# A Mamba-plus-experts kernel: the depthwise convolution moved to products with diagonal matrices

**Profiler page.** The page is one execution under the profiler, slowest core; times in us unless marked ns, Lnnn a source line. Parts: engine busy times, 40 slices in busy tenths (PEclk is TensorE's granted clock), DMA queues, the critical chain, the costliest instruction groups (busy, mean ns, idle before and its releaser), DMA issues.

```text
span 4779.7 us, 86718 instructions
## 1 busy us (share of the span) xinstructions
PE 4062.4 (85%) x24732; PEld 3124.3 (65%) x24732; DVE 4570.1 (96%) x6439; ACT 2605.7 (55%) x4022; POOL 2753.1 (58%) x3986
## 2 busy tenths in 40 slices
PE   4888888888888888888888888888888888888888
PEld 2566666666666666666666666666666666666666
DVE  2999999999999999999999999999999999999999
ACT  3655555555555555555555555555555555555553
POOL 3556656556556566565665565665655655656643
PEclk7999999999999999999999999999999999999999
DMA  1000000000000000000000000000000000000000
GB/s 46 5 10 6 8 8 10 10 6 10 6 10 10 11 6 7 9 10 10 6 10 6 11 10 10 6 8 8 10 10 6 10 6 10 10 11 6 8 3 10
DMA packets 44207, 44.58 MB, mean 9 GB/s; under 512 B 6969, under 2 KB 43330, under 8 KB 43634
## 3 DMA queue, kind: packets, MB, share of 16 engines
q1 hardware_dynamic: 43634, 37.97, 2.5%
HBM read 21.18 MB, written 16.78 MB: 8 GB/s over the span
## 4 chain that ended last, share of the span: by engine, by line
PE 51%; DVE 26%; issue 18%; DVEq 2%; ACT 2%; POOL 1%; SPq 0%; DMA 0%; ACTq 0%; POOLq 0%
PE ps_s L1016 20%; PE ps_x L1120 12%; PE ps_h L1130 11%; DVE h L943 10%; DVE yT L959 8%; PE ps_f L1016 6%; DVE acc L930 4%; ACT dA L749 1%; DVE wide L909 1%; PE ps_f L1074 1%; DVE yT L955 1%; DVE dt L897 1%; PE ps_s L1093 1%; DVEq L943 0%; DVEq L941 0%
## 5 line engine op out<-in xcount | busy, mean ns | idle before, releaser
L943 DVE TENSOR_TENSOR_SCAN h<-dA,state,ps_x 128x512 f32<-128x512 f32 x2048 | 2598.6, 1269 | 111.5 <-PE ps_x L1120 71.7
L591 POOL TENSOR_SCALAR xb<-duT,bc 128x512 f32<-128x512 f32 x2048 | 1407.7, 693 | 1190.1 <-PE ps_x L1120 1179.6
L749 ACT ACTIVATE dA<-dt,A 128x512 f32<-128x512 f32 x2048 | 1421.5, 714 | 438.7 <-DVE h L943 435.4
L1130 PE MATMUL ps_h<-ident,h 128*128 128x128 f32 x8192 | 1277.3, 279 | 291.2 <-DVE h L943 286.2
L959 DVE SCALAR_TENSOR_TENSOR yT<-ps_h,bc,yT 128x512 f32<-128x512 f32 x1920 | 1387.5, 723 | 0.2
L1120 PE MATMUL ps_x<-ident,xb 128*128 128x128 f32 x8192 | 1266.1, 278 | 94.0 <-DVE h L943 84.3
L1120 PEld LDWEIGHTS ps_x<-ident,xb 128*128 128x128 f32 x8192 | 1012.1, 143 | 413.8 <-DVE h L943 166.0
L1130 PEld LDWEIGHTS ps_h<-ident,h 128*128 128x128 f32 x8192 | 952.1, 143 | 405.7 <-DVE h L943 371.7
L1016 PE MATMUL ps_s<-w_exp,xnT 128*128 128x512 f32 x3072 | 978.0, 426 | 177.9 <-DVE acc L930 134.8
L1016 PEld LDWEIGHTS ps_s<-w_exp,xnT 128*128 128x128 f32 x3072 | 499.5, 189 | 454.8 <-DVE acc L930 186.2
L573 POOL TENSOR_TENSOR u<-u,dt 128x512 f32<-128x512 f32 x384 | 490.0, 1276 | 2.0 <-POOL u L567 0.2
(11 more groups left out here) (118 smaller groups left out, 3530.9 us busy)
## 6 DMA issues: line engine op xcount, KB each, us to landing
xin<-in_L_attn_x_dram SPq DMA_DIRECT2D x32, 512.0 KB, 3.8
out_dram<-acc SPq DMA_DIRECT2D x128, 128.0 KB, 1.7
xb<-in_L_attn_in_proj_w_dram SPq DMA_DIRECT2D x1, 1024.0 KB
yT<-in_L_ffn_We_dram SPq DMA_DIRECT2D x1, 1024.0 KB
u<-in_L_ffn_We_dram SPq DMA_DIRECT2D x1, 1024.0 KB
xb<-in_L_attn_fc_w_dram SPq DMA_DIRECT2D x2, 256.0 KB
xb<-n_L_attn_out_proj_w_dram SPq DMA_DIRECT2D x1, 512.0 KB
dA<-in_L_attn_x_proj_w_dram SPq DMA_DIRECT2D x1, 96.0 KB
```

The costliest lines, as they stand in the source:

```text
L591: pool.tensor_scalar(xb[:, n % 2, t, :], duT[:, ck.part, t, :], bc[:, ck.part, t, R + n:R + n + 1], 1.0, ALU.mult, ALU.mult).then_inc(xb_r ...
L749: act.activation(dA[:, k, :], dt[:, ck.part, k, :], ACT.Exp, scale=A[:, k, n:n + 1]).then_inc(dA_ready, 1)
L943: dve.tensor_tensor_scan(h[:, n % 2, k, :], dA[:, k, :], ps_x[q % 2][:], state[:, slot_before(ck), n, k:k + 1], ALU.mult, ALU.add).then_in ...
L1130: last = pe.transpose(ps_h[t % 2][:, k * P:(k + 1) * P], h[:, n % 2, k, t * P:(t + 1) * P], ident[:])
```

**Old kernel.**

| what | value |
|---|---|
| time, median of 3 runs | 4795.73 us (4789.92 to 4801.56) |
| the profiled execution: span | 4779.7 us |
| PE busy | 4062.4 us, 85% |
| DVE busy | 4570.1 us, 96% |
| ACT busy | 2605.7 us, 55% |
| POOL busy | 2753.1 us, 58% |
| scan, DVE L943, x2048 | 2598.6 us, one 1269 ns |
| add to `yT`, DVE L959, x1920 | 1387.5 us, one 723 ns |
| tap added, POOL L573, x384 | 490.0 us, one 1276 ns |
| tap scaled, ACT L700, x384 | 272.2 us, one 710 ns |
| DVE scan idle for PE's `ps_x` | 71.7 us in 162 waits |

**Reference program.**

```python
xn = _layernorm(x, axis=-1)
h = xn @ fc1_w.T + fc1_b
xc, z = jnp.split(h @ in_proj_w.T, 2, axis=-1)                  # 512 channels each
xp = jnp.pad(xc, ((0, 0), (d_conv - 1, 0), (0, 0)))              # d_conv = 4
u = sum((xp[:, w:w + L, :] * conv_w[:, w] for w in range(d_conv))) + conv_b
u = _silu(u)
dt_low, Bm, Cm = jnp.split(u @ x_proj_w.T, [dt_rank, dt_rank + d_state], axis=-1)
dt = softplus(dt_low @ dt_proj_w.T + dt_proj_b)
# for each time step t, 512 channels x 16 states:
#   state = exp(dt * A) * state + (dt * u) * B ;  y = sum over states of state * C
y = (y + u * D) * _silu(z)
out = x + (y @ out_proj_w.T) @ fc2_w.T + fc2_b + top2_of_8_experts(xn)
```

**Modification.** For each of 4 groups of channels and 4 taps, a 128 x 128 matrix with the tap's weights on its diagonal is made once, on POOL, before the loop. The convolution of a group is then four float32 products of 128 x 512 that accumulate in one `ps_f` bank, in two parts that are put in two steps; ACT evicts the bank to `u` and adds the bias. The scaled copies on ACT and the adds on POOL are gone. Some neighbouring jobs of PE move by a step or two. `duT` has one buffer instead of two, which makes room for the matrices; its eviction waits, tile by tile, until the last use of the previous chunk's tile.

```diff
-Q_XC = ((6, 7), (8, 9), (14, 15), (18, 19))
-Q_LOGIT = (10, 11)
-Q_LOGIT_TURN = (14,)
+Q_XC = ((6, 7), (8, 9), (16, 17), (18, 19))
+Q_CONV = ((10, 11), (13, 14), (20, 21), (22, 23))
+Q_LOGIT = (11, 12)
+Q_LOGIT_TURN = (15,)
...
-Q_CONV = (10, 14, 18, 23)
...
+        cw_diag = sb("cw_diag", [P, DT, TAPS, P])
...
-        duT = sb("duT", [P, 2, TB, DI])
+        duT = sb("duT", [P, TB, DI])
...
+            for k, w in product(range(DT), range(TAPS)):
+                pool.tensor_scalar(cw_diag[:, k, w, :], ident[:], cw[:, k, w:w + 1], 1.0, ALU.mult, ALU.mult).then_inc(consts_set, 1)
...
-                if w == 0:
...
-                    pool.tensor_scalar(u[:, f.part, k, :], xc[:, k % 2, 0:CT], cw[:, k, 0:1], cb[:, k:k + 1],
-                                       ALU.mult, ALU.add).then_inc(conv_chain, 1)
-                else:
...
-                    pool.tensor_tensor(u[:, f.part, k, :], u[:, f.part, k, :], dt[:, f.part, i % DT, :], ALU.add).then_inc(conv_chain, 1)
...
+                    if q == Q_CONV[k][-1] + 1:
+                        bank = take(f, (CONV, k))
...
-                        act.activation(dt[:, f.part, i % DT, :], xc[:, k % 2, w:w + CT], ACT.Identity,
-                                       scale=cw[:, k, w:w + 1]).then_inc(taps_ready, 1)
+                        act.activation(u[:, f.part, k, :], bank[:], ACT.Identity, bias=cb[:, k:k + 1]).then_inc(conv_ready, 1)
...
-                        if k == 0:
-
-                            wait(act, xb_ready, f.count(NSTATE * TB, -NSTATE * TB))
-                        act.copy(duT[:, f.part, k, :], bank[:]).then_inc(duT_ready, 1)
+                        wait(act, xb_ready, f.count(NSTATE * TB, k + 1 - TB))
+                        act.copy(duT[:, k, :], bank[:]).then_inc(duT_ready, 1)
...
+                elif kind == CONV:
+                    if part == 0:
+                        pe.wait_ge(xc_ready, f.count(DT, k + 1))
+                        pe.wait_ge(hist_set, f.count(DT, k + 1))
+                    for w in ((0, 1), (2, 3))[part]:
+                        last = mm(bank[:], cw_diag[:, k, w, :], xc[:, k % 2, w:w + CT], w, TAPS)
```

More of the change, by code:

```diff
@@ L64 @@
 Q_XB0 = 60
-XNT, LOGIT, LOGIT_TURN, XC, XDBL, BC, DELTA, DUT = "xnT", "logit", "logit_turn", "xc", "xd", "bc", "dt", "duT"
+XNT, LOGIT, LOGIT_TURN, XC, CONV, XDBL, BC, DELTA, DUT = "xnT", "logit", "logit_turn", "xc", "conv", "xd", "bc", "dt", "duT"
 GT, YG, OUT, Z, MOE = "gT", "yg", "out", "z", "moe"
@@ L79, in numbered @@
     return {(kind, k): at for k, at in enumerate(places)}
-FRONT_PLACES = {**numbered(XNT, Q_XNT), **numbered(XC, Q_XC), (LOGIT, 0): Q_LOGIT,
+FRONT_PLACES = {**numbered(XNT, Q_XNT), **numbered(XC, Q_XC), **numbered(CONV, Q_CONV), (LOGIT, 0): Q_LOGIT,
                 (LOGIT_TURN, 0): Q_LOGIT_TURN, (XDBL, 0): Q_XD, (BC, 0): Q_BC,
@@ L246, in mamba_moe_kernel @@
         z_ready = sem("z_ready")
-        taps_ready = sem("taps_ready")
-        conv_chain = sem("conv_chain")
+        conv_ready = sem("conv_ready")
         xnL_ready = sem("xnL_ready")
@@ L280, in mamba_moe_kernel @@
         N_LOADS = 15 + KT + TB
-        N_CONSTS = 5 + NE + 1 + 1
+        N_CONSTS = 5 + NE + 1 + 1 + DT * TAPS
         def turn_in(m, half):
@@ L358, in moe_added_before @@
             return moe_added_at(ck, i, 0) if j else moe_added_at(ck, i - TB, 1)
-        N_TAP = DT * (TAPS - 1)
-        N_CONV = DT * TAPS
         N_NORM = 4 + TB
@@ L380, in front_taken @@
             return {
-                XNT: (xnL_ready, f.count(KT, k + 1)), XC: (xc_ready, f.count(DT, k + 1)),
+                XNT: (xnL_ready, f.count(KT, k + 1)), XC: (xc_ready, f.count(DT, k + 1)), CONV: (conv_ready, f.count(DT, k + 1)),
                 LOGIT: (logit_ready, f.count(1, 1)), LOGIT_TURN: (gate_chain, f.count(N_GATE, 1)), XDBL: (xd_ready, f.count(1, 1)),
@@ L537, in norm @@
                     t = part - 3
-                    wait(pool, taps_ready, f.count(N_TAP))
-                    wait(pool, conv_chain, f.count(N_CONV))
+                    wait(pool, conv_ready, f.count(DT))
                     wait(pool, hist_saved, f.count(DT))
@@ L548, in clamp @@
                 pool.wait_ge(v_ready, f.count(DT, k + 1))
-                pool.wait_ge(conv_chain, f.count(N_CONV, N_CONV))
+                if k == 0:
+                    wait(pool, dA_ready, f.count(STEPS, -STEPS))
                 apart(pool, passed)
@@ L556, in times_u @@
                 pool.tensor_tensor(wide[:, k, :], dt[:, f.part, k, :], u[:, f.part, k, :], ALU.mult).then_inc(du_ready, 1)
-            def convolve(f, k, w):
-                if w == 0:
-                    pool.wait_ge(hist_set, f.count(DT, k + 1))
-                    if k == 0:
-                        wait(pool, yd_ready, f.count(TB, -TB))
-                    pool.wait_ge(xc_ready, f.count(DT, k + 1))
-                    apart(pool, passed)
-                    pool.tensor_scalar(u[:, f.part, k, :], xc[:, k % 2, 0:CT], cw[:, k, 0:1], cb[:, k:k + 1],
-                                       ALU.mult, ALU.add).then_inc(conv_chain, 1)
-                else:
-                    i = k * (TAPS - 1) + w - 1
-                    pool.wait_ge(taps_ready, f.count(N_TAP, i + 1))
-                    pool.wait_ge(conv_chain, f.count(N_CONV, k * TAPS + w))
-                    pool.tensor_tensor(u[:, f.part, k, :], u[:, f.part, k, :], dt[:, f.part, i % DT, :], ALU.add).then_inc(conv_chain, 1)
             def gate_y(b, t):
@@ L590, in scale_b @@
                     apart(pool, passed)
-                pool.tensor_scalar(xb[:, n % 2, t, :], duT[:, ck.part, t, :], bc[:, ck.part, t, R + n:R + n + 1],
+                pool.tensor_scalar(xb[:, n % 2, t, :], duT[:, t, :], bc[:, ck.part, t, R + n:R + n + 1],
                                    1.0, ALU.mult, ALU.mult).then_inc(xb_ready, 1)
@@ L633, in steps @@
                         for k in range(DT):
-                            if 0 <= q - Q_CONV[k] < TAPS:
-                                convolve(f, k, q - Q_CONV[k])
                             if q == Q_MIN[k]:
@@ L681, in front @@
                         if k >= 2:
-                            act.wait_ge(conv_chain, f.count(N_CONV, TAPS * (k - 2) + 1))
+                            act.wait_ge(front_filled, f.count(NF, FRONT_AT[(CONV, k - 2)] + 1))
                             act.wait_ge(hist_saved, f.count(DT, k - 1))
-                            act.wait_ge(taps_ready, f.count(N_TAP, (TAPS - 1) * (k - 1)))
                         act.activation(xc[:, k % 2, HIST:], bank[:], ACT.Identity, bias=b_xz[:, k:k + 1]).then_inc(xc_ready, 1)
-                    if q == Q_CONV[k] - 1:
-                        act.wait_ge(xc_ready, f.count(DT, k + 1))
-                        act.wait_ge(hist_set, f.count(DT, k + 1))
+                    if q == Q_CONV[k][-1] + 1:
+                        bank = take(f, (CONV, k))
                         if k == 0:
[L692 to L699, removed]
-                        act.activation(dt[:, f.part, i % DT, :], xc[:, k % 2, w:w + CT], ACT.Identity,
-                                       scale=cw[:, k, w:w + 1]).then_inc(taps_ready, 1)
+                            wait(act, yd_ready, f.count(TB, -TB))
+                        act.activation(u[:, f.part, k, :], bank[:], ACT.Identity, bias=cb[:, k:k + 1]).then_inc(conv_ready, 1)
                 if q == Q_LOGIT[-1] + 1:
@@ L705, in front @@
                 if q == Q_SILU:
-                    act.wait_ge(conv_chain, f.count(N_CONV, N_CONV))
+                    act.wait_ge(conv_ready, f.count(DT, DT))
                     act.activation(u[:, f.part, :, :], u[:, f.part, :, :], ACT.Silu).then_inc(u_ready, 1)
@@ L885, in front @@
                         else:
-                            dve.wait_ge(conv_chain, f.count(N_CONV, TAPS * (k - 2) + 1))
-                            dve.wait_ge(taps_ready, f.count(N_TAP, (TAPS - 1) * (k - 1)))
+                            dve.wait_ge(front_filled, f.count(NF, FRONT_AT[(CONV, k - 2)] + 1))
                         wait(dve, hist_saved, f.count(DT, max(k - 1, 0)))
```

**Effect.** Slower: a run takes 5.5% more time than it did.

The changed kernel takes 5059.03 us (5052.65 to 5063.07, 4 runs) against 4793.55 us for the kernel before beside it: 1.0547 times as long, with a 95% interval of 1.0532 to 1.0561. That is slower by 265 us. The forecast was 5010 us, in a range of 4915 to 5095.

A forecast was written before the change was run, and what follows sets the result against it. The prediction took DVE, busy 96%, to bound the kernel, with PE nearly as full in steps 8 to 24. 31 chunks at about 6.8 us, 211 us, plus 4 us of setup gave 5010 us, range 4915 to 5095.

The forecast's parts named there:

- PE is nearly as full as DVE there, and can't run ahead: Steps 8 to 24: PE has some 4 us to give against 13.8 us added, and works ahead at most about a step.
- The loss in steps 8 to 24: Walking through these steps with the new product costs gives 43.3 us against 35.9 in the trace, 7.4 us more a chunk.
- The relief of DVE's short instructions: Steps 8 to 24: short DVE instructions slowed beside POOL's adds get quicker; mostly hidden by new waits, about 1 us a chunk gained.
- Scalings on ACT and adds on POOL are off the path: The removed 12 scalings of 0.71 us on ACT and 12 adds of 1.28 us on POOL are both off the path.
- The single buffer of the scan input costs nothing: duT, read to its end by step 59 and rewritten from step 58 tile by tile, should cost nothing.
- The matrices cost 4 us before the loop: Making the 16 diagonal matrices adds some 4 us of setup before the loop.
- 31 chunks of about 6.8 us each: The 31 chunks with a next front each lose about 6.8 us, 211 us in all.
- The strongest way to the other side: Short DVE instructions lose long cases (about 95 us), PE's earlier slack absorbs most products, time 4740 us; chance of faster 0.06.

**Why the prediction was right in its range and direction, and where it was off.**

**The main cause of the measured outcome is TensorE's capacity in steps 8 to 23 of each chunk.** A chunk of 512 rows takes 64 steps, each with one scan and one add on VectorE (DVE). The change puts 13.8 us of float32 products a chunk (16 at 0.86 us) on TensorE (PE) within these 16 steps. Some 4.6 us of that were hidden, and 9.13 us a chunk come back as waits of DVE. Shown by: PE busy 43.42 of 43.61 us in that stretch while DVE, the bound engine before, is busy 33.96; with half of the products left out the kernel took 4856.1 us (1.0158 times the kernel before), with three quarters left out 4770.77 us (0.9978), all other parts of the change in place.

**PE is nearly as full as DVE there, and can't run ahead: right.** The forecast set the 13.8 us against about 4 us of idle time of PE. A quarter of the products (3.4 us) was free and the second quarter already cost 2.7 us a chunk, so the room was between the two. The 4 us were read from a window of 40 us that reaches 4.5 us past the start of step 24; over steps 8 to 23 PE's records leave 2.9 us idle in the mean. And PE does not bring idle time over from elsewhere: in steps 0 to 7 it is idle for 5.1 us before and after the change alike.

**The loss in steps 8 to 24 was forecast as 7.4 us a chunk; it was 9.3 us up to step 24: the mis-sized term.** The forecast walked through the steps, came to 43.3 us, and took off the 35.9 us that one chunk of before had taken. Both numbers were short of the mean over 30 chunks, 44.0 and 34.8 us. The base brought 1.1 of the 1.9 us: in the kernel before the stretch takes 33.5 us in 16 of the 30 chunks and 35.9 to 36.6 us in the other 14, nearly in turn, and the instance was one of the long ones. It is not the clock that makes them long: the first of these windows (columns: stretch, length, busy of PE, PEld, DVE, ACT and POOL, granted clock, DMA) is long with the full clock granted. DVE is busy 36.03 us in it with 52 instructions, against 33.11 us with 53 in the short one.

```profile
424.53:461.02 36.49, 31.71 (x198) 24.25 (x196) 36.03 (x52) 18.90 (x30) 29.15 (x38) 1.00 0.03 9
570.48:603.95 33.47, 31.05 (x198) 24.44 (x196) 33.11 (x53) 18.68 (x30) 28.64 (x38) 1.00 0.03 10
2467.61:2503.52 35.91, 32.83 (x198) 25.71 (x196) 35.11 (x52) 18.91 (x30) 28.01 (x36) 0.95 0.03 9
```

The other 0.7 us, at the end of the walk, are mostly TensorE's clock. In 19 of the 30 stretches of the changed kernel the granted clock was 1.00 throughout, the upper of its two levels, and they take 43.3 to 43.6 us, as the walk had it. In the other 11 it was 0.96 to 0.97, thus for a part of the time at the lower level, with PE busy all the while; these take 44.9 to 45.2 us, like this one:

```profile
1369.39:1414.62 45.23, 45.04 (x228) 31.62 (x226) 34.06 (x52) 14.75 (x24) 14.61 (x25) 0.96 0.02 7
```

That is 1.6 us for each of the 11, some 18 us of the whole loss. The kernel before has the lower level in 13 of its 30 stretches, but there DVE is the full engine: the long window at 1.00 above (36.5 us) is as long as those at 0.95.

**The relief of DVE's short instructions was forecast as 1 us a chunk; about 0.8 us shows in single steps.** The mechanism was there. The gate instruction that took 940 ns on average takes 182 ns now, and DVE is busy 39 us less in all. Three steps came out shorter by more than 0.1 us: step 9 by 0.13, step 17 by 0.30 and step 24 by 0.33 us. The first two are already inside the 9.3 us, so only 0.31 us is seen outside, in steps 24 to 31. The rest stands in steps where DVE now waits for PE, where its time only turned into more waiting. That POOL's adds were behind the long cases shows within the trace of before: the product of two tiles of 32 columns (`gw` and `prio`) ran 16 times beside such an add and took 1.08 to 1.30 us, and 16 times without one and took 0.17 to 0.18 us. When slowed, it ended with the add:

```profile
2493.43 1.27 POOL L573 TENSOR_TENSOR u<-u,dt 128x512 f32<-128x512 f32 x1
2493.62 1.12 DVE L850 TENSOR_TENSOR gw<-gw,prio 128x32 f32<-128x32 f32 x1
```

The Trainium skill, "GPSIMD Engine Reference", section "1. Specifications", says that GpSimd shares its SBUF interfaces with VectorE and contends with VectorE's instructions that have two SBUF inputs or run in a two-port mode. The trace agrees for the two-input case: that product has two SBUF inputs, while the scan, which has one input in PSUM, took 1269 ns with the adds and 1273 ns without. The copy of three columns that took 1.30 us has one input, and no run here shows its mode.

**Scalings on ACT and adds on POOL are off the path: right.** 155 and 557 us of their busy time went, and apart from the three steps above, where DVE's own instructions became shorter, no step got shorter by more than 0.04 us. No run took the scalings and the adds away singly.

**The single buffer of the scan input costs nothing: right.** Steps 56 to 63 differ by 0.01 us in sum.

**The matrices cost 4 us before the loop: the start came 7.0 us later.** 16 instructions on POOL took 5.6 us instead of 4, and PE waited 32.1 instead of 26.5 us for them. The other 1.4 us are not pinned down; the products of the first convolution, which also stand before the loop, weigh there, as the first scan starts 9.8 us earlier when half of the products are left out.

**31 chunks of about 6.8 us each: 30 pay, 9.13 us each.** The first chunk, which has the products but no output products of a previous chunk beside them, is only 0.7 us longer. The 6.8 us do not follow from the forecast's own terms either: 7.4 us less 1 us is 6.4 us a chunk, which would have given 4998 us instead of 5010. By terms: 30 times 9.13 instead of 31 times 6.8, that is 63 us more, and 3 us of start.

**The strongest way to the other side, that PE's slack absorbs the products: no.** That needed slack of PE in the steps around, and there is little in reach. When the products were spread over 16 steps instead of 8, one product a step, the kernel still took 5006.35 us (1.0433 times the kernel before).

**What to carry to other kernels.**

An engine with 85% busy time over the span can be full in the stretch where work is added. Compare the new work with the idle time of that engine in that stretch, and expect the excess to come back nearly one for one: here 6.9 us of products removed gave 6.5 us a chunk. Work is moved well only from an engine that waits less to one that waits more in the same stretch; here 12 adds a chunk were taken off POOL, which had time, and 16 products given to PE, which had room for about 4. And take the base of such a sum from the mean of many repetitions, not from one.

**What the runs showed that I had not expected.**

- A wait's name can be wrong by coincidence, a hundred times in one trace: 106.9 us were put down to ScalarE's decay factors, and moving its evictions left the time as it was (5057.6 against 5059.0 us) and nearly all of the label (97.6 us). The test is cheap: all 102 scans so labelled start 0.10 to 0.22 us after the end of their transposes, as those labelled TensorE do, and the factor each of them needs was finished at least 1.05 us earlier.
- Order of jobs on shared banks is part of the schedule: giving one projection the bank that VectorE reads late stopped TensorE for 1.31 us in a chunk, and step 16 went from 4.66 to 2.18 us when the placement was mended.
- A fuller TensorE did not keep its clock up throughout. The changed kernel spent 253.5 us of its span at the lower of the two levels of the clock (1.2 GHz), the kernel before 185.7 us (mean granted clock 0.975 and 0.981). In steps 8 to 23 it lengthened 11 of 30 stretches by 1.6 us each, now that TensorE is the engine that is short there; why it fell in these and not in the others is open.
- Nearly every second chunk of the kernel before was longer: 33.5 us for steps 8 to 23 in one kind, 35.9 to 36.6 us in the other, with VectorE busy 33.11 and 36.03 us. The same short gate instruction of VectorE took 0.17 us in the first kind and 1.12 us in the second, where it ran beside an add of GpSimd. A single chunk shows only one of the two.
